# Order of TensorE's work in a three-layer graph kernel: count pieces behind dense units, sums of two quads side by side

### What does this kernel compute?

```python
def _gcn_norm(edge_index, n_nodes):
    loop = jnp.arange(n_nodes, dtype=edge_index.dtype)
    src = jnp.concatenate([edge_index[0], loop])
    dst = jnp.concatenate([edge_index[1], loop])
    deg = jax.ops.segment_sum(jnp.ones_like(dst, dtype=jnp.float32), dst, num_segments=n_nodes)
    dinv = jnp.where(deg > 0, jax.lax.rsqrt(jnp.maximum(deg, 1.0)), 0.0)
    return (src, dst, dinv[src] * dinv[dst])

def _gcn_conv(x, W, b, src, dst, norm, n_nodes):
    msg = (x @ W)[src] * norm[:, None]
    return jax.ops.segment_sum(msg, dst, num_segments=n_nodes) + b

h = _gcn_conv(x, W1, b1, src, dst, norm, n)
h = _gcn_conv(h, W2, b2, src, dst, norm, n)
h = _gcn_conv(h, W3, b3, src, dst, norm, n)
out = _layernorm(x + h)
```

### What does the change do?

In layer 0's loop on TensorE, a quad that has dense units now does all of them before any of its count pieces, where one piece stood directly behind the quad's sum and the others behind the first unit. ScalarE's loop follows: it widens the counts of the first two units of the next quad ahead of the copies of the pieces, and those of any further unit behind them. In layers 1 and 2 TensorE goes through the quads by twos: it sums both, and then does the placing and the dense units of the first and of the second. VectorE's and GpSimd's loops are as before, as is ScalarE's in layers 1 and 2.

```diff
--- before.py
+++ after.py
@@ -1379,13 +1379,16 @@
             def dense_layer(layer):
                 for u in units_at(layer, -1):
                     dense_unit(layer, u)
-                for q in range(DENSE_QUADS):
-                    g, a = QUAD[QUAD_AT[layer] + q]
-                    sum_quad(QUAD_AT[layer] + q)
-                    if a == 0 and q > 0:
-                        place_group(g - 1)
-                    for u in units_at(layer, q):
-                        dense_unit(layer, u)
+                for first in range(0, DENSE_QUADS, 2):
+                    pair = range(first, min(first + 2, DENSE_QUADS))
+                    for q in pair:
+                        sum_quad(QUAD_AT[layer] + q)
+                    for q in pair:
+                        g, a = QUAD[QUAD_AT[layer] + q]
+                        if a == 0 and q > 0:
+                            place_group(g - 1)
+                        for u in units_at(layer, q):
+                            dense_unit(layer, u)
 
             def first_layer():
                 for q in range(LAYER_QUADS[0]):
@@ -1403,8 +1406,9 @@
                         pe.wait_ge(turn_copied, TILES - 2)
                         pe.wait_ge(h_ready, TILES - 3)
                         multiply_part(TURN_BANK, turned_sb, range(0, FB // 2))
-                    for w in windows[:1]:
-                        build_window(w)
+                    if not units:
+                        for w in windows[:1]:
+                            build_window(w)
                     if a == 0 and q > 0:
                         place_group(g - 1)
                     if not units:
@@ -1416,12 +1420,10 @@
                         for t in finished_at(0, q):
                             multiply_tile(TURN_OF[0][t], TURN_BANK)
                     build(q)
-                    for u in units[:1]:
+                    for u in units:
                         dense0_unit(u)
-                    for w in windows[1 if units else 2:]:
+                    for w in windows[0 if units else 2:]:
                         build_window(w)
-                    for u in units[1:]:
-                        dense0_unit(u)
 
             def last_tile(layer):
                 if layer > 0:
@@ -1665,17 +1667,17 @@
                     if q == LAYER_QUADS[0] - 1:
                         keep_turned(TILES - 2)
                         scale_rows(0, TILES - 3, h_sb, TILES - 3)
-                    keep_windows(windows[:1 if units else 2])
+                    if not units:
+                        keep_windows(windows[:2])
                     for t in finished_at(0, q + 1):
                         keep_turned(TURN_OF[0][t])
                     for k in splits0_at(q):
                         high0(k)
-                    if units:
-                        keep_windows(windows[1:])
-                    for u in units0_at(q + 1):
+                    for u in units0_at(q + 1)[:WIDE0_SLOTS]:
                         widen_a0(u)
-                    if not units:
-                        keep_windows(windows[2:])
+                    keep_windows(windows[0 if units else 2:])
+                    for u in units0_at(q + 1)[WIDE0_SLOTS:]:
+                        widen_a0(u)
                     if q < LAYER_QUADS[0] - 2:
                         for t in finished_at(0, q):
                             scale_rows(0, t, h_sb, TURN_OF[0][t])
```

### Where does the old version spend its time?

How to read it: one execution, slowest core, us unless ns; L and a number is a source line. 1 busy time by engine, 2 the same in 40 slices (tenths; PEclk the granted TensorE clock), 3 DMA queues, 4 the chain that set the end, 5 groups by cost and what they waited for, 6 DMA issues and landing times.

```text
span 2632.8 us, 32953 instructions
## 1 busy us (share of the span) xinstructions
PE 2122.4 (81%) x10212; PEld 1189.5 (45%) x10212; DVE 1469.8 (56%) x3674; ACT 792.4 (30%) x1502; POOL 1599.4 (61%) x1680
## 2 busy tenths in 40 slices
PE   6735777888888876768988898988679999999885
PEld 6311223444444432224555555555445655555542
DVE  8425765666666653434444454445646666666666
ACT  0402443333433322222322322233322222222211
POOL 0375666666666666645666666666466666666664
PEclk7756788989998988888999999999889999999997
DMA  7755677677787766656777777777767777887875
GB/s 250 255 167 176 219 231 207 193 211 209 212 249 214 234 209 212 209 172 178 222 206 208 214 228 231 239 233 229 222 201 226 241 238 234 254 262 246 254 240 190
DMA packets 286714, 580.98 MB, mean 221 GB/s; under 512 B 72915, under 2 KB 132240, under 8 KB 286544
## 3 DMA queue, kind: packets, MB, share of 16 engines
q0 software_dynamic: 131344, 429.32, 55.0%
q1 hardware_dynamic: 155200, 149.59, 17.5%
HBM read 511.68 MB, written 67.06 MB: 220 GB/s over the span
## 4 chain that ended last, share of the span: by engine, by line
PE 44%; issue 7%; another core or an unknown queue 6%; DVE 6%; ACT 1%; DVEq 0%; DMA 0%; SPq 0%; ACTq 0%
PE ps L1374 30%; PE ps L1255 9%; PE ps L1297 2%; DVE acc L2242 2%; PE ps L1266 1%; DVE acc L2030 1%; PE ps L1267 1%; PE ps L1303 0%; PE ps L1331 0%; DVE h_sb L2039 0%; DVE onehot L1995 0%; ACT y_rows L1627 0%; DMA onehot<-a_dram 0%; DVE ln L2098 0%
## 5 line engine op out<-in xcount | busy, mean ns | idle before, releaser
L1028 POOL DMA_INDIRECT ring<-y_dram,kept x1632 | 1570.5, 962 | 908.3 <-issue 444.5
L2242 DVE SCALAR_TENSOR_TENSOR acc<-ps,acc 128x512 f32<-128x512 f32 x494 | 340.7, 690 | 483.4 <-PE ps L1374 229.5
L1255 PE MATMUL ps<-ring,onehot 128*32 128x512 f32 x3264 | 477.9, 650 | 22.5 <-DMA ring<-y_dram,kept 19.1
L1374 PE MATMUL ps<-dense_first,wide_a 128*128 128x512 f32 x1144 | 334.0, 414 | 61.2 <-DVE acc L2242 30.8
L1374 PEld LDWEIGHTS ps<-dense_first,wide_a 128*128 128x128 f32 x1144 | 219.1, 197 | 160.9 <-issue 55.2
L1627 ACT CAST wide_a<-onehot 128x512 fp32r<-128x512 uint8 (+1 forms) x297 | 172.2, 593 | 384.3 <-PE ps L1374 166.2
L1995 DVE TENSOR_TENSOR onehot<-ps,kept 128x128 f32<-128x128 f32 x408 | 115.7, 285 | 269.8 <-remote 158.4
L1374 PE MATMUL ps<-dense_next,wide_a 128*128 128x512 f32 x820 | 243.9, 406 | 25.9 <-DVE acc L2242 15.2
L1374 PE MATMUL ps<-dense_first,y_rows 128*128 128x512 f32 x756 | 223.3, 418 | 27.7 <-DVE acc L2242 21.6
L1331 PE MATMUL ps<-ring,onehot 128*128 128x245 bf16 x494 | 102.2, 299 | 136.8 <-issue 53.0
L1297 PE MATMUL ps<-w,w_sb 128*128 128x512 f32 x368 | 193.0, 674 | 19.7 <-issue 16.2
(11 more groups left out here) (294 smaller groups left out, 2379.1 us busy)
## 6 DMA issues: line engine op xcount, KB each, us to landing
onehot<-a_dram SPq DMA_DIRECT2D x456, 64.0 KB
ring<-y_dram,kept POOLq DMA_INDIRECT x1632, 5.3
y_dram<-acc SPq DMA_DIRECT2D x99, 256.0 KB
a_dram<-ring SPq DMA_DIRECT2D x19, 784.0 KB
acc<-in_x_dram SPq DMA_DIRECT2D x1, 12288.0 KB
y_dram<-acc SPq DMA_DIRECT2D x12, 1024.0 KB
out_dram<-acc SPq DMA_DIRECT2D x48, 256.0 KB
w_sb<-in_x_dram SPq DMA_DIRECT2D x24, 256.0 KB
```

What stands on the lines that cost most here:

```text
L1028: pool.indirect_dma_start(ring[:, s, :], None, y_dram[layer], bass.IndirectOffsetOnAxis(ap=rows, axis=0)).then_inc(done, 16)
L1255: mm = pe.matmul(ps[at:at + WIDE, g % BANKS, :], wide_hot[:, r, k, :], ring[:, RING_ORDER[r] * CPQ + k, :], start=opens, stop=closes, tile ...
L1374: mm = pe.matmul(ps[:, bank, :], wide_slots[n % WIDE_SLOTS][:, P * k:P * (k + 1)], y_parts[(TILES * (layer - 1) + tile) % YSLOTS][:, part, :],
L2242: dve.scalar_tensor_tensor(out=rows, in0=ps[:, UNIT_BANKS[n % len(UNIT_BANKS)], :], scalar=0.5, in1=rows, op0=ALU.mult, op1=ALU.add).then_ ...
```

### How fast was the old version?

| | before |
|---|---|
| time, median of 3 runs | 2625.01 us (2622.51 to 2629.41) |
| profiled execution, its own time | 2634.65 us |
| its span in the profile | 2632.8 us |
| TensorE matmul busy | 2122.4 us (81%) |
| VectorE busy | 1469.8 us (56%) |
| ScalarE busy | 792.4 us (30%) |
| GpSimd busy | 1599.4 us (61%) |
| mean granted TensorE clock | 0.899 |

### What happened to the run time?

The kernel now needs 2.5% more time.

The changed kernel takes 2691.48 us (median of 9 runs, 2681.46 to 2728.59), the kernel before 2626.3 us beside it (10 runs): a ratio of 1.0248, 95% interval 1.0228 to 1.0269. It is 2.5% slower, where a gain of 1.3% was forecast. One of the nine runs (2728.59 us, granted clock 0.873) counts as slow and is left out of the ratio.

A forecast was written before the change was run, and what follows sets the result against it. The prediction took TensorE to set the pace in layers 1 and 2; 18 to 30 us saved there and 15 us net in layer 0 made about 38 us, giving 2590 us, 2560 to 2635 in 8 of 10 cases.

The forecast's parts named there:

- TensorE sets the pace in layers 1 and 2, and GpSimd follows with some room: Layers 1 and 2: TensorE's sums and units set the pace; GpSimd needs about 5.0 us a quad, quads take 5.9.
- 18 to 30 us of saving: Layers 1 and 2: the part of the 24 to 42 us saved by 120 pairs that reaches the end.
- A pair saves 0.2 to 0.35 us on TensorE: Layers 1 and 2: fewer changes between narrow sums and dense units; 120 pairs save 24 to 42 us.
- About a quarter of that is lost where the chain is on VectorE or on something unseen: Layers 1 and 2: about a quarter of the time TensorE is off the chain, leaving 18 to 30 us.
- The second sum finds its data, staged five quads ahead: Layers 1 and 2: ring and hot rows are staged five quads ahead, so a pair's second sum should find its data.
- Layer 0 gains 15 us net: Layer 0: count pieces behind the units come later than their inputs, widened counts come sooner; 15 us net gain.
- the counterweight: Layer 0: units follow each other with two slots, 26.0 us of idle there already; set against the gain.
- At worst, four units in a row overrun the three banks while VectorE adds a group, about 2650 us: Four units overrun the banks, layer 0's units wait for each other: 0.3 us in most of 400 quads; slower 0.14.
- the 38 us of savings: Whole kernel: 18 to 30 us from layers 1 and 2 plus 15 us net from layer 0, about 38 us.

### Why was the prediction wrong?

**The main cause.** In layers 1 and 2 the other engines hear late of what TensorE has done, and the paired sums turn that lateness into long stalls. While GpSimd gathers without a pause (a stream), TensorE's semaphore updates lag behind the ends of its records: in layer 1 by 2.9 us on average before the change and 3.0 us after it, at most 10.6 and 14.6 us. Of the updates that are more than 1 us late, about two thirds come through behind the last gather of a stream, often 2.6 to 2.8 us after it is issued. TensorE can run three dense units on its three banks without news, and then it stops. In layer 1 of the kernel before no such stall was longer than 5.6 us (7.5 us, with updates up to 12.6 us late, for the same order of layer 1 on another chip); in the changed one seven lasted 8.3 to 11.9 us, 72 us together. There TensorE's busy time fell by 12.5 us, as the pairs were to bring, its idle time rose by 44.0 us, and the layer took 723.1 us instead of 691.7. With the paired sums alone the kernel was 1.8% slower. With two gathers for a quad (the rows that TensorE sums at once) instead of four, so that half of what it sums is old rows, the updates were 0.03 us late in layer 1, and the same pairing made the kernel 27.0 us faster (2404.02 to 2377.02 us).

**It takes both, the late updates and the paired order.** The order alone costs nothing, as the run with two gathers shows. The lateness alone does not bring the long stalls: with TensorE's order as before, and GpSimd held back until two quads were summed so that its gathers came in eights, updates in layer 1 were up to 14.2 us late, and 18 units were told of more than 10 us late, as many as in the changed kernel. Yet TensorE's longest stall there was 6.6 us, and layer 1 took no longer (694.0 us; the same order of TensorE with ordinary gathers took 696.6 us on that chip). The whole kernel was 0.8% slower, for which layer 2 took 11.6 us more without a stall over 5.5 us.

**What the order adds** is read from the trace alone. All seven long stalls lie in the pairs that open a group: two sums, the placing of the finished group, three units, and then TensorE waits for a bank, while VectorE has to hear of the placing and add the group before it adds the units. A sum that comes through frees a slot of the ring, and GpSimd goes on with four more gathers; two sums side by side let it go on with eight. In layer 1 there were seven streams of 16 gathers where before there was one, with 67.1 us of TensorE's idle time from their start to 4 us behind their last issue, against 3.8 us. With the paired sums alone the long stalls were much the same (six of 9.2 to 12.0 us), but only 33.2 us lay with four such streams, so an unbroken stream is not the whole of it. Why a stall is about twice as long in this order as with single sums, no run shows.

**Step by step.**

- "TensorE sets the pace in layers 1 and 2, and GpSimd follows with some room." This is the step that failed. GpSimd needs 5.0 us for a quad and a quad took 5.8 to 5.9 us, and I read the difference as slack. Most of the late updates came through in those pauses, and TensorE's waits hung on them. Halving the number of gathers took layer 1 from 691.7 to 583.8 us with TensorE's order unchanged: 74.3 us less idle time of TensorE and 33.5 us less busy time, at a granted clock of 1.00 instead of 0.96. So 18 to 30 us of saving were counted in layers 1 and 2, and the two layers took 44.0 us longer.
- "A pair saves 0.2 to 0.35 us on TensorE." About right: two sums and four units took 9.37 us instead of 9.74 us in an undisturbed stretch, 0.37 us less, and with two gathers a quad, layers 1 and 2 together fell by 28.8 us for 120 pairs, 0.24 us each.
- "About a quarter of that is lost where the chain is on VectorE or on something unseen." I discounted these stretches and did not look into them. There lay the price: an idle VectorE that waits for a unit long finished is neither VectorE's time nor slack.
- "The second sum finds its data, staged five quads ahead." It did: the waits of sums for gathered rows were 15.8 us in the whole execution, 19.1 before.
- "Layer 0 gains 15 us net." It lost: with the new order of layer 0 alone the kernel was 0.4% slower (2671.01 against 2658.98 us), and in the full change layer 0 took 10.1 us more, from first sum to last. In the same 93 quads on one chip, TensorE idled 16.3 us less ahead of the count pieces, as expected, and some 10 to 17 us more ahead of the units (by which of three runs with layer 0 as before it is set beside), which now follow each other without a piece between them; the counterweight was named and put too low. The rest was in no term: TensorE was busy 16.7 us longer. Why is open.
- "At worst, four units in a row overrun the three banks while VectorE adds a group, about 2650 us." The place was right and the reason wrong. The banks do run out in that order, but with VectorE idle; four units in a row cost 1.9 us of waits for VectorE's add in layer 1 once the updates were prompt. The price was low as well: 0.3 us in all 400 quads, less the 38 us of savings, gives 2707 us, and 2650 us takes 210 of them.

What is left open: the halved number of gathers both ended the late updates and left GpSimd half idle, and no run separates the number of gathers from GpSimd's load as such. Nor does that run say what the prompt updates alone are worth, as its 583.8 us for 120 quads are 4.9 us a quad, under the 5.0 us that GpSimd needs for four gathers. Through which path a gather holds TensorE's updates back was not found.

### What carries over to other kernels?

Before an average is read as slack (5.0 us of work in a 5.8 us beat), ask what the engine waits for in each pause, and whether others need that pause. Where an engine stands idle for a matmul whose record has long ended, compare the semaphore updates with the ends of the records before the order of the work is tuned. A lateness that an order of work absorbs can stall another order: updates up to 14.2 us late cost waits of at most 6.6 us in layer 1 with single sums, and with paired sums, at up to 14.6 us, waits of up to 11.9 us.

### What did the runs show of the hardware?

I had not expected that the updates of TensorE's completions depend on what GpSimd does. With four gathers a quad they came 2.9 to 3.0 us late on average in layer 1 and up to 14.6 us in the changed kernel; with two they came 0.03 us late. It is TensorE's updates alone: in the kernel before, from 1200 to 1880 us, VectorE's and ScalarE's came 0.01 us behind the ends of their records. The bytes do not matter: with rows of 1 KB instead of 2 KB the lateness stayed at 2.9 to 3.0 us and the time at 0.9976 of the kernel before. Three updates of units that take 1.8 us each arrived within 0.18 us, so it is the news that is late and not the work. And each long stall was paid twice: in the one at 1312.7 us the clock granted to the idle TensorE fell from 1.00 to 0.50 (2.4 to 1.2 GHz), and the next four matmuls took 2.05 us instead of 1.07; behind the other six of layer 1 they took 2.04 or 2.05 us.
